# Sharing the first sort of a graph kernel between TensorE and GpSimd, and moving the second sort under the gather

**Profiler page.** The page is one execution under the profiler, slowest core; times in us unless marked ns, Lnnn a source line. Parts: engine busy times, 40 slices in busy tenths (PEclk is TensorE's granted clock), DMA queues, the critical chain, the costliest instruction groups (busy, mean ns, idle before and its releaser), DMA issues.

```text
span 3305.0 us, 45507 instructions
## 1 busy us (share of the span) xinstructions
PE 2151.6 (65%) x11889; PEld 1474.2 (45%) x11890; DVE 1814.8 (55%) x4512; ACT 761.6 (23%) x1471; POOL 1738.2 (53%) x1701
## 2 busy tenths in 40 slices
PE   0192774035555544299725666587887869999999
PEld 0040221023334324166514555355555647777776
DVE  4929996035555557244444888876676762122221
ACT  0183995000000001022121000011111114333433
POOL 1488777767777742400147999867777750000000
PEclk9996997567777765599966555588888889999999
DMA  1072000035433330211331111123333330000000
GB/s 58 23 287 102 1 1 2 1 117 156 133 104 105 105 64 18 105 60 62 105 118 54 38 37 37 44 82 98 100 100 100 99 67 1 8 8 0 8 8 7
DMA packets 124557, 216.60 MB, mean 66 GB/s; under 512 B 36426, under 2 KB 85216, under 8 KB 121056
## 3 DMA queue, kind: packets, MB, share of 16 engines
q0 software_dynamic: 57280, 123.50, 13.8%
q1 hardware_dynamic: 67232, 92.62, 8.4%
HBM read 160.58 MB, written 55.43 MB: 65 GB/s over the span
## 4 chain that ended last, share of the span: by engine, by line
POOL 37%; PE 26%; issue 10%; DVE 3%; DMA 2%; ACT 1%; DVEq 0%; ACTq 0%; POOLq 0%; SPq 0%
POOL arena L585 13%; POOL work L585 12%; PE banks L884 11%; POOL arena L634 9%; PE banks L912 5%; PE banks L837 3%; PE banks L822 3%; POOL routed_nodes L618 2%; DMA work<-routed_outputs,place_x 1%; PE banks L830 1%; POOL work L626 1%; PE banks L789 1%; DVE work L1870 1%; PE banks L950 0%; PE banks L815 0%
## 5 line engine op out<-in xcount | busy, mean ns | idle before, releaser
L597 POOL DMA_INDIRECT sorted_edges<-early x392 | 435.5, 1111 | 231.2 <-issue 123.4
L773 PE MATMUL banks<-work 128*128 128x256 f32 x832 | 298.8, 524 | 373.0 <-DMA work<-relation_table,idx 373.0
L585 POOL DMA_INDIRECT arena<-gat_table,idx x416 | 432.7, 1040 | 142.6 <-issue 126.3
L585 POOL DMA_INDIRECT work<-relation_table,idx x416 | 395.1, 950 | 133.1 <-issue 133.1
L773 PEld LDWEIGHTS banks<-work 128*128 128x128 f32 x832 | 208.1, 262 | 463.6 <-issue 341.8
L1032 PE MATMUL banks<-arena 128*128 128x260 f32 x832 | 306.0, 493 | 110.8 <-DVE work L1957 108.3
L634 POOL TENSOR_SCALAR arena<-work,node_id 128x512 bf16<-128x512 bf16 x208 | 320.8, 1563 | 49.8 <-DMA work<-column_rows 49.8
L1550 DVE TENSOR_TENSOR X<-X,banks 128x256 f32 x416 | 174.9, 420 | 207.5 <-PE banks L773 161.6
L1808 DVE SCALAR_TENSOR_TENSOR X<-banks,wf,X 128x256 f32 (+1 forms) x200 | 88.9, 480 | 350.0 <-PE banks L912 350.0
L1224 ACT ACTIVATE arena<-banks,bn_t,bn_s 128x320 f32<-128x320 f32 x320 | 196.3, 616 | 312.3 <-PE banks L884 312.0
L1032 PEld LDWEIGHTS banks<-arena 128*128 128x128 f32 x832 | 162.0, 228 | 224.4 <-DVE work L1957 157.0
(11 more groups left out here) (283 smaller groups left out, 3578.5 us busy)
## 6 DMA issues: line engine op xcount, KB each, us to landing
relation_table<-work SPq DMA_DIRECT2D x25, 1024.0 KB, 3.9
work<-column_rows SPq DMA_DIRECT2D x104, 128.0 KB, 2.9
arena<-in_L_ffn_W_dram SPq DMA_DIRECT2D x16, 512.0 KB, 5.0
routed_nodes<-work SPq DMA_DIRECT2D x29, 256.0 KB, 2.4
work<-routed_nodes SPq DMA_DIRECT2D x58, 128.0 KB, 2.0
routed_outputs<-work SPq DMA_DIRECT2D x58, 128.0 KB, 1.7
work<-relation_table,idx POOLq DMA_INDIRECT x416, 2.8
arena<-gat_table,idx POOLq DMA_INDIRECT x416, 2.8
```

What stands on the lines that cost most here:

```text
L585: pool.indirect_dma_start(dest[c][u], None, table, bass.IndirectOffsetOnAxis(ap=idx[:, at:at + 1], axis=0)).then_inc(arrived[c], 16)
L597: pool.indirect_dma_start(sorted0, bass.IndirectOffsetOnAxis(ap=place0[:, c:c + 1], axis=0), record[:, c, :], None).then_inc(sc_done[b], 16)
L773: mm = pe.matmul(bank[2 * b + u // 2][:, (u % 2) * D:(u % 2 + 1) * D], S[b][:, u, :], G[b][u], start=True, stop=True)
```

**Starting point.**

| what | value |
|---|---|
| median of 3 runs | 3308.39 us (3306.96 to 3309.64) |
| the profiled execution, its own time | 3306.72 us |
| its span | 3305.0 us |
| PE busy | 2151.6 us (65%) |
| DVE busy | 1814.8 us (55%) |
| POOL busy | 1738.2 us (53%) |
| ACT busy | 761.6 us (23%) |
| granted TensorE clock, mean | 0.802 |
| first sort's scatters, POOL | 392, busy 435.5 us |
| relation gather, POOL | 416, busy 395.1 us |

**Task.**

```python
x = x + rgcn(layernorm(x), weight, src, dst, edge_type_8, edge_weight)    # first
x = x + routed_ffn(layernorm(x), ...)                                     # second
x = x + gat(layernorm(x), stack([src, dst]), W, a_l, a_r)                 # third
x = x + expert_ffn(layernorm(x), ...)                                     # fourth

def rgcn(h, weight, edge_src, edge_dst, edge_rel, edge_norm):
    msg = h[edge_src] * edge_norm[:, None]
    agg = segment_sum(msg, edge_rel * N + edge_dst, num_segments=R * N).reshape(R, N, 8, 32)
    return einsum('rnbi,rbio->nbo', agg, weight.reshape(R, 8, 32, 32)).reshape(N, 256)
```

**Change tried.** The first 280 columns of the first sort are still scattered. The last KS = 112 are placed on TensorE instead: the two 32-bit words of their records are cut into five pieces of 11 bits (two for the first word, three for the second), which go into five PSUM banks, and decode0 joins the result with what was scattered by a bitwise OR. The second sort, which ran while the scatters ran, is cut into its 98 groups of four columns, and one group is put behind each of the first 98 steps of the loop over gathered rows, in the instruction streams of TensorE and VectorE both. It takes banks 4 and 5, so the products of the loop use banks 0 to 3 with two steps in flight instead of four. One scalar_tensor_tensor now makes all the slot one-hots of a column, in place of one tensor_scalar for each piece. The gather waits for the first sort alone, and the transposed columns of the second sort go to HBM after the loop.

```diff
     RING = 6
+    KS = 112
+    KG = KS // 4
+    NP = 5
...
+        slot0_f = part_of_early(e1, KS)
+        tile0_f = part_of_early(e1 + KS, KS)
+        vals0 = part_of_early(e1 + 2 * KS, NP * KS // 2).bitcast(F16).rearrange("p (a c) -> p a c", a=NP)
...
-        slot_oh = [wk(oh0 + u * 528 + 208, P).bitcast(F16) for u in range(4)]
-        away = [wk(10048 + k * 208, 208).bitcast(F16) for k in range(2)]
+        slot_oh = [wk(oh0 + u * 528 + 208, NP * P // 2).bitcast(F16) for u in range(4)]
+        away = [wk(4480 + k * 208, 208).bitcast(F16) for k in range(2)]
...
-        scatters = EC // (2 * SC)
+        R1 = EC // 4 // BUF
+        assert KS % 4 == 0 and (EC - KS) % (2 * SC) == 0
+        assert EC // 4 <= (rounds4 - 1) * BUF and (EC // 4) % BUF
+        scatters = (EC - KS) // (2 * SC)
...
-            pool.wait_ge(order_ok, 2)
+            pool.wait_ge(order_ok, 1)
...
-            def sort_group(j, first, last):
+            def sort_group(j, pieces, at, first=False, last=False):
                 for u in range(4):
                     pe.wait_ge(oh_ready, j * 4 + (u + 1))
                     if u >= 2:
                         pe.wait_ge(toh_ok, j * 2 + (u - 1))
-                    for f in range(2):
-                        mm = pe.matmul(bank[f][:, 0:T], slot_oh[u][:, f * P:(f + 1) * P], tile_oh[u],
+                    for f in range(pieces):
+                        mm = pe.matmul(bank[at + f][:, 0:T], slot_oh[u][:, f * P:(f + 1) * P], tile_oh[u],
                                        start=(first and u == 0), stop=(last and u == 3))
                     mm.then_inc(oh_used[u], 1)
 
             totals_mm(2)
-            for k in range(2):
+            for k in range(4):
                 pe.wait_ge(t_ev[k], LEAD + NT)
-            sort_group(0, True, False)
-            with pe.Fori(1, EC // 4 - 1) as j:
-                sort_group(j, False, False)
-            sort_group(EC // 4 - 1, False, True)
-
-
-            pe.wait_ge(cols_step, 1)
-            pe.wait_ge(t_ev[2], LEAD + NT)
-            for c in range(-(-T // P)):
-                n = min(P, T - c * P)
-                tr = pe.transpose(bank[2][0:n, c * P:(c + 1) * P], col_f[:, c * P:c * P + n], ident[:, :])
-            tr.then_inc(cols_step, 1)
-            pe.wait_ge(cols_step, 3)
-
-            pe.wait_ge(order_ok, 2)
-            with pe.Fori(0, rounds4) as i:
+            sort_group(0, NP, 0, first=True)
+            with pe.Fori(1, KG - 1) as j:
+                sort_group(j, NP, 0)
+            sort_group(KG - 1, NP, 0, last=True)
+
+            pe.wait_ge(order_ok, 1)
+
+            def edge_sums(i, groups, first=False):
                 for b in range(BUF):
                     pe.wait_ge(g_in[b], i * 64 + 64)
                     pe.wait_ge(s_ready, i * BUF + (b + 1))
-                    pe.wait_ge(acc_ok[b], LEAD + i * UG)
+                    pe.wait_ge(acc_ok[(b - 2) % BUF], LEAD + i * UG + (UG if b >= 2 else 0))
                     for u in range(UG):
-                        mm = pe.matmul(bank[2 * b + u // 2][:, (u % 2) * D:(u % 2 + 1) * D], S[b][:, u, :],
+                        mm = pe.matmul(bank[2 * (b % 2) + u // 2][:, (u % 2) * D:(u % 2 + 1) * D], S[b][:, u, :],
                                        G[b][u], start=True, stop=True)
                     mm.then_inc(g_used[b], 1)
+                    if b < groups:
+                        sort_group(i * BUF + (b + KG), 2, 4, first=(first and b == 0), last=(groups < BUF and b == groups - 1))
+
+            edge_sums(0, BUF, first=True)
+            with pe.Fori(1, R1) as i:
+                edge_sums(i, BUF)
+            for i in range(R1, rounds4):
+                edge_sums(i, min(BUF, max(0, EC // 4 - i * BUF)))
...
+            def far_tiles(j, group, tiles):
+                for u in (2, 3):
+                    act.wait_ge(oh_used[u], LEAD + group)
+                    step.done(act.activation(away[u - 2], iota_tile[:, :], ACT.Abs, scale=-1.0,
+                                             bias=tiles[:, ds(j * 4 + u, 1)]))
+                    step.settle()
+                    act.activation(tile_oh[u], away[u - 2], ACT.Relu, scale=-1.0, bias=ones[:, 0:1]).then_inc(toh_ok, 1)
...
+            with act.Fori(0, KG) as j:
+                step.enter(j, 2)
+                far_tiles(j, j, tile0_f)
+            step.leave(KG)
...
+                    mask = (1 << PIECE) - 1
+                    kept = b[:, 0:KS]
+                    for f, (word, low) in enumerate(((0, 0), (0, PIECE), (1, 0), (1, PIECE), (1, 2 * PIECE))):
+                        step.done(dve.tensor_scalar(kept, record[:, EC - KS:EC, word], low, mask,
+                                                    ALU.logical_shift_right, ALU.bitwise_and))
+                        step.settle()
+                        step.done(dve.tensor_copy(vals0[:, f, :], kept))
+                        step.settle()
...
-            def sort1():
-
-                def group(j):
-                    for u in range(4):
-                        c = j * 4 + u
-                        dve.wait_ge(oh_used[u], LEAD + j)
-                        if u < 2:
-                            dve.tensor_scalar(tile_oh[u], iota_tile[:, :], tile_f[:, ds(c, 1)], None, ALU.is_equal)
-                        for f in range(2):
-                            last = dve.tensor_scalar(slot_oh[u][:, f * P:(f + 1) * P], iota_slot[:, :],
-                                                     slot_f[:, ds(c, 1)], vals[:, f, ds(c, 1)],
-                                                     ALU.is_equal, ALU.mult)
-                        last.then_inc(oh_ready, 1)
-
-                with dve.Fori(0, EC // 4) as j:
-                    group(j)
+            def sort_group(j, group, slots, tiles, values, pieces):
                 for u in range(4):
-                    dve.wait_ge(oh_used[u], LEAD + EC // 4)
-
-
-                step.done(dve.tensor_copy(wordf[0], bank[0][:, 0:T]))
+                    c = j * 4 + u
+                    dve.wait_ge(oh_used[u], LEAD + group)
+                    if u < 2:
+                        dve.tensor_scalar(tile_oh[u], iota_tile[:, :], tiles[:, ds(c, 1)], None, ALU.is_equal)
+                    dve.scalar_tensor_tensor(out=slot_oh[u][:, 0:pieces * P].rearrange("p (f s) -> p f s", s=P),
+                                             in0=iota_slot[:, :].unsqueeze(1).to_broadcast([P, pieces, P]),
+                                             scalar=slots[:, ds(c, 1)],
+                                             in1=values[:, :, ds(c, 1)].to_broadcast([P, pieces, P]),
+                                             op0=ALU.is_equal, op1=ALU.mult).then_inc(oh_ready, 1)
+
+            def share_of_sort0():
+
+                with dve.Fori(0, KG) as j:
+                    sort_group(j, j, slot0_f, tile0_f, vals0, NP)
+                for u in range(4):
+                    dve.wait_ge(oh_used[u], LEAD + KG)
+                step.done(dve.tensor_copy(wordf, bank[0][:, 0:T]))
...
+            def end_of_sort1():
+
+                for u in range(4):
+                    dve.wait_ge(oh_used[u], LEAD + KG + EC // 4)
+                step.done(dve.tensor_copy(wordf1, bank[4][:, 0:T]))
+                step.settle()
+                step.done(dve.scalar_tensor_tensor(out=words1[:, 0, :], in0=bank[5][:, 0:T], scalar=float(1 << PIECE),
+                                                   in1=wordf1, op0=ALU.mult, op1=ALU.add))
...
             def decode0():
 
                 dve.wait_ge(sorted_in, 16)
+                for k in range(2):
+                    step.done(dve.tensor_tensor(sorted_sb[:, :, k], sorted_sb[:, :, k], words[:, k, :],
+                                                ALU.bitwise_or))
...
-            sort1()
+            share_of_sort0()
...
-            def edge_round(i, first, last):
+            def edge_round(i, groups, first=False, last=False):
                 bs = buckets(0, i)
                 for b in range(BUF):
                     if b < 2 or not last:
                         weighted(i + (b + 2) // BUF, (b + 2) % BUF, first and b < 2)
                     add_up(i, b, bs)
-
-            edge_round(0, True, False)
-            with dve.Fori(1, rounds4 - 1) as i:
-                edge_round(i, False, False)
-            edge_round(rounds4 - 1, False, True)
+                    if b < groups:
+                        sort_group(i * BUF + b, i * BUF + (b + KG), slot_f, tile_f, vals, 2)
+
+            edge_round(0, BUF, first=True)
+            with dve.Fori(1, R1) as i:
+                edge_round(i, BUF)
+            for i in range(R1, rounds4 - 1):
+                edge_round(i, min(BUF, max(0, EC // 4 - i * BUF)))
+            end_of_sort1()
+            edge_round(rounds4 - 1, 0, last=True)
```

(102 more changed lines are left out.)

**Estimate beforehand.** GpSimd was taken to set the pace before and after where the change acts, with the second sort adding a chain in the gather loop. 3308 - 150 + 275 + 15 = 3448 us; predicted 3445 us, range 3365 to 3530 us.

**Effect.** The edit cost 5.3% of the run time.

The changed kernel takes 3481.46 us (median of 4 runs, 3476.55 to 3488.68) against 3307.68 us before: a ratio of 1.0526, with a 95% interval of 1.0507 to 1.0546. It is slower by 174 us. Its profiled span is 3474.8 us, 169.8 us longer than the 3305.0 us of before.

The account below looks back on a forecast made before the run.

Parts of the forecast that it names:

- the main mechanism: Gather loop: product, additions, sort group's one-hots and last matmuls stand in a chain, 7.9 us a step against 5.1 us.
- the step of the chain: Gather loop: 2.9 us products, 2.1 us additions, 2.3 us one-hots, 0.6 us last matmuls and semaphores; 7.9 us a step.
- the scatters saved: First sort: 112 scatters at 1.34 us leave the path, 150 us; TensorE's share, about 126 us, fits under the remaining 280.
- 275 + 15 = 290 us: Gather loop: 98 steps x 2.8 us = 275 us more, and some 15 us for register loads and the second sort's end.
- The rival for a faster kernel: Gather loop: waits overlap, VectorE alone sets 5.6 us a step; loop grows only 49 us, about 3210 us; faster: chance 0.10.

**Why the prediction was right.**

I forecast 3445 us, between 3365 and 3530 us, slower with a chance of 0.88, and 3481.46 us was measured. The direction and the main mechanism were right. Two terms of the sum were off: the step of the chain was made too long, and the scatters saved were counted in full. The two errors had opposite signs, and that they largely cancelled was luck.

**Main cause, and the step that carried the forecast: the loop becomes a chain.** The forecast was that the product of a step (four gathered tiles), its addition, the one-hots of a group of the second sort and that group's last matmuls stand one behind the other, because VectorE adds before it makes the one-hots and TensorE takes the group before the next product. That is what happened. The gather loop grew from 536.9 to 757.3 us. Making the one-hots before the addition on VectorE, with all work left as it is, brought the loop to 593.4 us and the time to 3316.01 us. With the second sort taken out of the loop, and the halved banks kept, the loop took 536.4 us.

**The size of the chain's step was too large.** The forecast had 7.9 us against 5.1 us for four gathers; the trace has 7.4 us against 5.0 us (216 and 320 gathers in 400 us). The additions (2.1 us forecast, 2.1 measured) and one-hots (2.3 and 2.1) held. The mis-sized term was the product's eight matmul instructions. The forecast gave them 2.9 us, from rows of before. In the new loop they take 234.3/832 = 0.28 us each, 2.25 us. What is left of the 7.4 us, about 0.9 us, is the group's last matmuls and the hand-overs, for which the forecast had 0.6 us. The granted clock differs as well. It was 0.77 in this stretch of the kernel before (busy us and instructions of PE, PEld, DVE, ACT, POOL; granted clock, DMA share, GB/s):

```profile
750.00:1150.00 400.00, 225.83 (x640) 157.61 (x640) 219.01 (x641) 0.00 (x0) 302.85 (x320) 0.77 0.40 121
```

It was 0.74 with the second sort taken out of the loop. Where the sort's matmuls stand between the products it was 0.91 in the changed kernel and 0.94 with the one-hots made before the addition. All in all the loop grew by 220 us, not by 275 + 15 = 290 us.

**The step that missed: that the 112 scatters are saved in full.** The forecast took 150 us off and said that TensorE's share of the first sort fits under the 280 scatters that remain. In time it does: it ends at about 411 us, the scatters at 622 us. But it does not run beside them for free. For the share VectorE makes the one-hots by scalar_tensor_tensor with two SBUF inputs, and these instructions held a single scatter for 88.53 us, so the gather started only 54.4 us earlier. With tensor_scalar (one SBUF tensor in) in its place the gather started 88.1 us earlier still, at 541.72 us, and the kernel took 3386.34 us. 54.4 + 88.1 = 142.5 us is near the 141 us that 112 scatters at their undisturbed 1.26 us come to. The 150 us had used a mean of 1.34 us, in which two held scatters of 10.45 and 10.24 us are counted.

The trace of before had already shown the effect, and the forecast did not use it. VectorE's 25 scalar_tensor_tensor, one close behind another, end at 261.05 us; the scatter that began beside them ends at 261.88 us, 0.83 us later:

```profile
247.52 13.53 DVE L1360 SCALAR_TENSOR_TENSOR arena<-arena,totals 128x392 f32<-128x392 f32 x25
...
251.43 10.45 POOL L597 DMA_INDIRECT sorted_edges<-early  x1 [0.30 <-issue]
```

The errors in sum: the loop grew by 70 us less than forecast, the scatters saved 96 us less, and 4 us came in elsewhere. -70 + 96 + 4 = 30 us, which leads from the 140 us of the forecast's sum to the 170 us by which the span grew.

**The rival for a faster kernel** (the waits overlap and VectorE's work alone sets the step at 5.6 us) failed, as the forecast had argued from the order of instructions. It is what the kernel does once VectorE makes the one-hots before the addition: 5.7 us a step. With that and the share's one-hots by tensor_scalar the idea does pay: 3224.79 us, a ratio of 0.9748 to before.

**The Trainium skill** bears on the missed step. "SBUF — State Buffer", section "Who interferes with whom", says that a VectorE instruction with two SBUF inputs contends with a GpSimd instruction that reads SBUF. Its section "SBUF: two separate sides" adds that whichever of the two starts first has the shared ports for its whole instruction, and that the other is blocked altogether. The trace agrees in kind, with the 88.53 us above. It differs in extent: by the page the block lasts for one instruction, while here it lasted until the end of a whole row of instructions of 0.87 us, with shorter one-input instructions between some of them. The measurement decides.

**What to carry to other kernels.**

When work is interleaved into a loop of two engines that already hand results to each other, write down the order on both engines and follow one turn around: if the added work is waited for by one and issued by the other behind the old hand-over, its time adds to the step instead of filling gaps, and the order of two calls can decide whether the idea pays at all (164 us of loop here, where the change with both losses mended gains 84 us over before). Before merging several one-input VectorE instructions into one with two SBUF inputs, look at what GpSimd does in that stretch: here the merged form took less of VectorE's time (1893.2 us busy in the whole kernel against 1934.4 us) and held the scatters for 88 us. And the granted clock read in a loop with idle time need not be that of the same loop with other work in the gaps: 0.77 before, 0.91 after.

**What the hardware showed that I had not expected.**

A GpSimd indirect DMA was held by VectorE instructions with two SBUF inputs not for one of them but until the last of the row had ended: 88.53 us under the changed kernel's instructions of 640 elements, 127.44 us with each of these split into three of at most 256, and it ended 0.85 and 0.84 us after the last one. In the kernel before, 25 such instructions of 392 elements held one for 10.45 us, which ended 0.83 us after the last. The same 0.84 us shows where one long instruction holds one scatter: in the changed kernel this tensor_tensor, which reads two SBUF tensors, ends at 295.11 us and the scatter at 295.95 us, while the reduction of the same length behind it, with one input, holds nothing.

```profile
284.57 10.54 DVE L1392 TENSOR_TENSOR arena<-iota_tile,totals 1x9984 f32<-1x9984 f16 x1
285.71 10.24 POOL L605 DMA_INDIRECT sorted_edges<-early  x1 [0.30 <-issue]
295.14 10.54 DVE L1395 TENSOR_REDUCE arena<-arena 1x416 f32<-1x9984 f32 x1
296.26 0.96 POOL L605 DMA_INDIRECT sorted_edges<-early  x1 [0.30 <-issue]
```

In the gather loop the same two-input form comes in runs of about 2 us with one-input work behind it, and there no gather was held for long: their mean is 976 ns against 950 ns before, the longest 1.34 us. What stays open is why some scatters still get through before one is held to the end: ten beside the one-hots of TensorE's share, whose first two-input instruction starts at 306.83 us (they started at 306.37 to 319.90 us and took 0.96 to 1.52 us each), and two beside the 25 instructions of before (1.00 and 1.31 us). No run here tells what the held one missed.
